# Row maxima of two heads in one instruction, put on rows by a VectorE block transpose

## The diff under test

A step still makes four score tiles, but those of two heads alternate: two tiles of the same query rows go to the two halves of one tensor of two banks, and one VectorE instruction takes both maxima. There are two such tensors, four banks in place of three; the bank `misc` is gone. The causal units visit the query tiles in the order 0, 3, 1, 2. ScalarE takes the high part from `neg_max` before the transpose, VectorE the low part, and one VectorE transpose of 32x32 blocks (128x32, bfloat16) turns both. Each maximum then lies in four pieces of 32 elements on four groups of partitions, and eight DMAs per group of heads (two parts, four pieces) take them to the two rows, all of them after the transpose.

```diff
@@ -51,7 +51,8 @@
 LEAD = 6
 PV_AT = 1
 TURN_AT = 2
-SQ_BUFS, SK_BUFS, PT_QUADS, VB_BUFS = 3, 2, 2, 3
+SQ_PAIRS, SK_BUFS, PT_QUADS, VB_BUFS = 2, 2, 2, 3
+PAIR_ORDER = ((0, 1, 2, 3), (0, 3, 1, 2))
 QUADS = NG * NT
 TOKENS = B * S
 CHOICES = 2
...
@@ -184,7 +185,8 @@
         vb = [sb(f"vb{i}", [P, NT, KVH, STRIP]) for i in range(VB_BUFS)]
         neg_max = sb("neg_max", [P, NG, GH * NT])
-        max_rows = sb("max_rows", [GH * NT, NG, 2, P], BF16)
+        max_parts = sb("max_parts", [P, NG, 2, GH * NT], BF16)
+        max_rows = sb("max_rows", [P, NG, BLOCK], BF16)
         probs = sb("probs", [P, PT_QUADS, GH, S])
         turned = sb("turned", [P, 2, S // BLOCK, BLOCK])
         rec = sb("rec", [P, 2, S // BLOCK])
...
@@ -198,10 +200,10 @@
-        score_q = [ctx.enter_context(nc.psum_tensor(f"score_q{i}", [P, S], F32)) for i in range(SQ_BUFS)]
+        score_q = [ctx.enter_context(nc.psum_tensor(f"score_q{i}", [P, 2, S], F32)) for i in range(SQ_PAIRS)]
+        q_banks = [t[:, i, :] for t in score_q for i in range(2)]
         score_k = [ctx.enter_context(nc.psum_tensor(f"score_k{i}", [P, S], F32)) for i in range(SK_BUFS)]
         pv = ctx.enter_context(nc.psum_tensor("pv", [P, S], F32))
-        misc = ctx.enter_context(nc.psum_tensor("misc", [P, S], F32))
         side = ctx.enter_context(nc.psum_tensor("side", [P, S], F32))
         first_consts = [(ident[:], "ident"), (bd_q, "bd_q"), (bd_k, "bd_k")]
...
@@ -253,7 +255,7 @@
         base_spilled, normed_spilled = sem("base_spilled"), sem("normed_spilled")
         score_ready, max_done = sem("score_ready"), sem("max_done")
-        max_t_ps, max_hi_done, max_lo_done = sem("max_t_ps"), sem("max_hi_done"), sem("max_lo_done")
+        max_hi_done, max_lo_done, max_turned = sem("max_hi_done"), sem("max_lo_done"), sem("max_turned")
         max_row_in = [sem(f"max_row_in{g}") for g in range(NG)]
         exp_ready, exp_done, pv_quads = sem("exp_ready"), sem("exp_done"), sem("pv_quads")
         pv_turned, rec_done, scaled, o_paired = sem("pv_turned"), sem("rec_done"), sem("scaled"), sem("o_paired")
...
@@ -316,6 +319,11 @@
         def left_over(beside, last):
             return [f for at in sorted(beside) if at > last - 1 + 2 / 4 for f in beside[at]]
+
+        def q_tile(c, j, i):
+
+            s = NT * (j % 2) + i
+            return j // 2 * 2 + s % 2, PAIR_ORDER[is_b(c)][s // 2]
         def behind(j, lag, c):
...
@@ -475,9 +483,12 @@
                         cc, g = found
                         for i, row in enumerate(MAX_ROWS):
-                            wait(sp, (max_hi_done, max_lo_done)[i], cc * NG + g + 1)
-                            sp.dma_start(stacks(cc)[0][row:row + 1, GH * g:GH * (g + 1), :],
-                                         max_rows[:, g, i, :]).then_inc(max_row_in[g], 16)
+                            wait(sp, max_turned, cc * NG + g + 1)
+                            rows = stacks(cc)[0][row:row + 1, GH * g:GH * (g + 1), :]
+                            for a in range(P // BLOCK):
+                                at = a * BLOCK + i * GH * NT
+                                sp.dma_start(rows.rearrange("p h (i a r) -> p (h i) a r", a=P // BLOCK, r=BLOCK)[:, :, a, :],
+                                             max_rows[at:at + GH * NT, g, :]).then_inc(max_row_in[g], 16)
                     for f, piece in beside.get(j, ()):
                         f(piece)
...
@@ -759,13 +770,15 @@
                             wait(act, exp_ready, cc * TILES + n + 1)
                             nc.scalar.activation(probs[:, e % PT_QUADS, i, q0:S], score_k[n % SK_BUFS][:, q0:S],
                                                  ACT.Exp, scale=SCALE[is_b(cc)]).then_inc(exp_done, 1)
+                        found = group_behind(j, GH, c)
+                        if found and i == 0:
+
+                            cc, g = found
+                            wait(act, max_done, cc * PAIRS + (g + 1) * GH * NT // 2)
+                            wait(act, max_turned, (cc - 1) * NG + g + 1)
+                            nc.scalar.activation(max_parts[:, g, 0, :], neg_max[:, g, :], ACT.Copy).then_inc(max_hi_done, 1)
                         for f, piece in after_tile(beside, j, i):
                             f(piece)
-                    if found := group_behind(j, GH, c):
-
-                        cc, g = found
-                        wait(act, max_t_ps, cc * NG + g + 1)
-                        nc.scalar.activation(max_rows[:, g, 0, :], misc[0:GH * NT, 0:P], ACT.Copy).then_inc(max_hi_done, 1)
                 for f, piece in left_over(beside, j):
                     f(piece)
...
@@ -1019,13 +1032,26 @@
             def run(c, beside):
                 for j in steps(c, beside):
                     for i in range(NT):
-                        if is_unit(c) and j < QUADS:
-                            g, h, n = j // GH, j % GH, j * NT + i
-                            width = P * (i + 1) if is_b(c) else S
-                            wait(dve, score_ready, c * TILES + n + 1)
-                            nc.vector.tensor_reduce(neg_max[:, g, h * NT + i:h * NT + i + 1],
-                                                    score_q[n % SQ_BUFS][:, 0:width], AX.X, ALU.max,
+                        if is_unit(c) and j < QUADS and i % 2:
+                            pair = (j * NT + i) // 2
+                            h, t = q_tile(c, j, i)
+                            width = P * (t + 1) if is_b(c) else S
+                            wait(dve, score_ready, c * PAIRS + pair + 1)
+                            nc.vector.tensor_reduce(neg_max[:, h // GH, (h - 1) % GH * NT + t:h % GH * NT + t + 1:NT],
+                                                    score_q[pair % SQ_PAIRS][:, :, 0:width], AX.X, ALU.max,
                                                     negate=True).then_inc(max_done, 1)
+                        found = group_behind(j, GH, c)
+                        if found and i == 1:
+
+                            cc, g = found
+                            wait(dve, max_hi_done, cc * NG + g + 1)
+                            nc.vector.tensor_tensor(max_parts[:, g, 1, :], neg_max[:, g, :], max_parts[:, g, 0, :],
+                                                    ALU.subtract).then_inc(max_lo_done, 1)
+                        if found and i == 2:
+                            cc, g = found
+                            wait(dve, max_lo_done, cc * NG + g + 1)
+                            nc.vector.transpose(max_rows[:, g, :], max_parts[:, g, :, :].rearrange("p i n -> p (i n)")
+                                                ).then_inc(max_turned, 1)
                         found = group_behind(j, LEAD + NT, c)
                         if found and i == TURN_AT:
...
@@ -1166,14 +1186,6 @@
                 return next(m for m in range(n - 1, -TILES, -1) if (m + TILES * (m < 0)) % banks == n % banks) + 1
             def run(c, beside):
-
-                def max_rows_out(j):
-
-                    if found := group_behind(j, GH, c):
-                        cc, g = found
-                        wait(pe, max_done, cc * TILES + (g + 1) * GH * NT)
-                        wait(pe, max_lo_done, cc * NG + g)
-                        nc.tensor.transpose(misc[0:GH * NT, 0:P], neg_max[:, g, :], ident[:]).then_inc(max_t_ps, 1)
                 for j in steps(c, beside):
                     if c == 0 and j == FIRST_HEADS:
...
@@ -1187,16 +1199,18 @@
                     for i in range(GH):
                         if is_unit(c) and j < QUADS:
-                            n = j * NT + i
-                            width = P * (i + 1) if is_b(c) else S
-                            wait(pe, max_done, c * TILES + bank_read(n, SQ_BUFS))
-                            ins = nc.tensor.matmul(score_q[n % SQ_BUFS][:, 0:width],
-                                                   stacks(c)[0][0:ROWS_MAX, j, i * P:(i + 1) * P],
-                                                   stacks(c)[1][0:ROWS_MAX, kv(c, j), 0:width], start=True, stop=not is_b(c))
+                            pair = (j * NT + i) // 2
+                            h, t = q_tile(c, j, i)
+                            width = P * (t + 1) if is_b(c) else S
+                            bank = score_q[pair % SQ_PAIRS][:, i % 2, :]
+                            wait(pe, max_done, c * PAIRS + pair + 1 - SQ_PAIRS)
+                            ins = nc.tensor.matmul(bank[:, 0:width], stacks(c)[0][0:ROWS_MAX, h, t * P:(t + 1) * P],
+                                                   stacks(c)[1][0:ROWS_MAX, kv(c, h), 0:width], start=True, stop=not is_b(c))
                             if is_b(c):
-                                ins = nc.tensor.matmul(score_q[n % SQ_BUFS][:, width - P:width], ident_bf[:], mask_qk[:],
+                                ins = nc.tensor.matmul(bank[:, width - P:width], ident_bf[:], mask_qk[:],
                                                        start=False, stop=True)
```

(27 more changed lines are left out.)

## What the kernel has to compute

```python
# cross attention, units 0 to 3 (one batch each)
energy = jnp.einsum('nqhd,nkhd->nhqk', q, k)
energy = jnp.where(mask == 0, -1e20, energy)
attn = jax.nn.softmax(energy / jnp.sqrt(E), axis=-1)
out = jnp.einsum('nhql,nlhd->nqhd', attn, v).reshape(N, S, H * D)
...
# causal attention, units 4 to 7 (one batch each)
scores = jnp.einsum('bqhd,bkhd->bhqk', q, k) * scale
scores = jnp.where(causal[None, None], scores, jnp.finfo(scores.dtype).min)
probs = jax.nn.softmax(scores, axis=-1)
attn = jnp.einsum('bhqk,bkhd->bqhd', probs, v).reshape(B, S, NH * HD)
```

## Where the time went without the edit

| | before |
|---|---|
| median of 3 runs | 850.65 us |
| the profiled execution | 852.12 us |
| its span | 850.3 us |
| TensorE busy | 704.2 us (83%) |
| TensorE weight loads busy | 420.0 us (49%) |
| VectorE busy | 520.0 us (61%) |
| ScalarE busy | 397.0 us (47%) |
| GpSimd busy | 274.7 us (32%) |
| VectorE busy, 240 to 330 us | 77.5 of 90 us |
| TensorE busy, 240 to 330 us | 82.6 of 90 us |

### Its profile

The page is one execution under the profiler, slowest core; times in us unless marked ns, Lnnn a source line. Parts: engine busy times, 40 slices in busy tenths (PEclk is TensorE's granted clock), DMA queues, the critical chain, the costliest instruction groups (busy, mean ns, idle before and its releaser), DMA issues. The chain is left out here.

```text
span 850.3 us, 13946 instructions
## 1 busy us (share of the span) xinstructions
PE 704.2 (83%) x4696; PEld 420.0 (49%) x4697; DVE 520.0 (61%) x1174; ACT 397.0 (47%) x708; POOL 274.7 (32%) x362
## 2 busy tenths in 40 slices
PE   0376989789989989979988888874199999999992
PEld 0221322323322323544544444533199999999992
DVE  2456887589889987778777775734623333333330
ACT  1223767356656656645555454530334444444430
POOL 3333344122322412312221201201435555555542
PEclk9756999999999999999999998975589999999997
DMA  8699336611820620623845613421013322223321
GB/s 146 217 313 262 129 117 170 180 50 32 241 71 3 182 79 2 181 82 110 234 144 169 169 57 125 153 72 50 13 34 51 50 45 49 47 47 50 50 38 19
DMA packets 48287, 89.91 MB, mean 106 GB/s; under 512 B 9208, under 2 KB 33788, under 8 KB 47072
## 3 DMA queue, kind: packets, MB, share of 16 engines
q1 hardware_dynamic: 34346, 63.66, 26.1%
q0 software_dynamic: 10944, 22.97, 12.6%
q10 hardware_dynamic: 2948, 2.66, 1.2%
HBM read 54.86 MB, written 34.15 MB: 105 GB/s over the span
## 5 line engine op out<-in xcount | busy, mean ns | idle before, releaser
L760 ACT ACTIVATE probs<-score_k 128x512 f32<-128x512 f32 (+3 forms) x512 | 248.0, 515 | 219.4 <-PE score_k L1209 109.9
L1026 DVE TENSOR_REDUCE neg_max<-score_q 128x1 f32<-128x512 f32 (+3 forms) x512 | 280.4, 580 | 91.7 <-PE score_q L1197 50.1
L1209 PE MATMUL score_k<-w 99*128 99x512 bf16 (+3 forms) x384 | 140.2, 365 | 18.6 <-DMA w<-max_rows 15.2
L1193 PE MATMUL score_q<-w 97*128 97x512 bf16 (+3 forms) x384 | 145.0, 380 | 12.4 <-DVE neg_max L1026 12.3
L1437 PE MATMUL up<-h_t,up_weights 128*128 128x128 f32 x1248 | 148.3, 278 | 0.0
L1437 PEld LDWEIGHTS up<-h_t,up_weights 128*128 128x128 f32 x1248 | 145.2, 195 | 0.1
L1193 PEld LDWEIGHTS score_q<-w 97*128 97x128 bf16 x384 | 38.6, 101 | 111.1 <-DVE neg_max L1026 75.5
L1556 DVE TENSOR_TENSOR g_t<-up,silu 128x512 f32<-128x512 f32 x39 | 27.0, 692 | 103.0 <-ACT silu L1474 103.0
L1468 ACT ACTIVATE up_weights<-w 128x2048 f32 x39 | 74.4, 1911 | 14.7 <-issue 10.1
L1381 POOL DMA_INDIRECT out<-y,rows_o x39 | 62.6, 1604 | 49.8 <-DVE y L1562 48.9
L1474 ACT ACTIVATE silu<-up 128x512 f32<-128x512 f32 x39 | 23.3, 597 | 112.7 <-PE up L1437 112.7
(11 more groups left out here) (188 smaller groups left out, 798.2 us busy)
## 6 DMA issues: line engine op xcount, KB each, us to landing
w<-in_w POOLq DMA_DIRECT2D x24, 512.0 KB, 5.1
w<-ka_d SPq DMA_DIRECT2D x3, 1536.0 KB, 12.3
w<-qa_d SPq DMA_DIRECT2D x3, 1536.0 KB, 11.9
x<-in_x SPq DMA_DIRECT2D x8, 512.0 KB, 7.1
ka_d<-w SPq DMA_DIRECT2D x4, 768.0 KB, 3.6
qa_d<-w SPq DMA_DIRECT2D x8, 384.0 KB, 5.8
qb_d<-w SPq DMA_DIRECT2D x8, 384.0 KB, 3.3
w<-qb_d SPq DMA_DIRECT2D x2, 1536.0 KB
```

Of the source, the lines that this page charges most:

```text
L760: nc.scalar.activation(probs[:, e % PT_QUADS, i, q0:S], score_k[n % SK_BUFS][:, q0:S], ACT.Exp, scale=SCALE[is_b(cc)]).then_inc(exp_done, 1)
L1026: nc.vector.tensor_reduce(neg_max[:, g, h * NT + i:h * NT + i + 1], score_q[n % SQ_BUFS][:, 0:width], AX.X, ALU.max, negate=True).then_inc ...
L1193: ins = nc.tensor.matmul(score_q[n % SQ_BUFS][:, 0:width], stacks(c)[0][0:ROWS_MAX, j, i * P:(i + 1) * P], stacks(c)[1][0:ROWS_MAX, kv(c, ...
L1209: ins = nc.tensor.matmul(score_k[n % SK_BUFS][:, q0:S], stacks(cc)[1][0:ROWS_EXP, kv(cc, h), kt * P:(kt + 1) * P], stacks(cc)[0][0:ROWS_EX ...
```

## Forecast, written ahead of the run

The prediction took VectorE and TensorE to wait for each other in the attention units, VectorE being the busier. Added wait of 38 us less 23 us saved gave +15 us, so 865 us, between 838 and 892.

## On the chip

| | before | after |
|---|---|---|
| median, 4 runs each | 850.67 us | 934.33 us |
| span of the profiled execution | 850.3 us | 931.2 us |
| TensorE waits for the rows of maxima (matmuls) | 22.8 us, 13 times | 103.1 us, 32 times |
| TensorE busy in its matmuls | 704.2 us | 726.9 us |
| granted TensorE clock, mean | 0.916 | 0.887 |

What follows compares the result with a forecast made beforehand.

Steps and rivals of the forecast that it cites:

- Saved work: In the attention units, 256 pair maxima for 512 single ones and no TensorE transposes would save 20 to 25 us.
- Landing of the last row: Eight DMA issues per group on the SyncE queue would land the last row 5.8 us after the block transpose.
- Wait per group: Key-side matmul would wait about 2.4 us for the row, 2 us more than before, 64 us in 32 groups.
- How much of the wait reaches the end: VectorE would still have up to two pairs to read, 1.1 us each, so about 60% counts, 38 us.

## Review

### Why the prediction was wrong

The kernel became 83.7 us slower (850.7 to 934.3 us). The forecast was 15 us slower (865 us, 838 to 892), so the direction was right and the size far off.

The main cause is the number of DMAs that carry the row maxima: eight per group of heads in place of two, issued one behind the other on the SyncE queue at 0.59 us each. In the group looked at, the last row lands 6.1 us after the VectorE transpose. TensorE stands for the rows 103.1 us in all, 22.8 us before the change. With eight DMAs put into the kernel before, its pieces and packets unchanged, it took 970.4 us in one run, 120 us more; with the changed kernel's pieces sent in four DMAs the time was 827.0 us, 107 us less than with eight.

- Saved work, forecast at 20 to 25 us (fewer and wider maxima, no TensorE transpose and no stop before it): the total is right. With the rows of maxima unused on both sides, so that nothing waits for them, the change is worth 829.0 - 804.7 = 24.3 us.
- Landing of the last row, forecast at 5.8 us after the transpose, as eight issues of 0.51 us and a landing of 1.7: 6.1 us in the group looked at. This is close in part by luck. The landing counts from the start of its own issue, so only seven issues stand ahead of it, and one started every 0.63 us: 7 x 0.63 + 1.7 = 6.1 us. With the 0.51 us of the forecast seven would give 5.3.
- Wait per group, forecast at 2.4 us, 2 us more than before (its own times, 308.3 less 305.7, give 2.6): 103.1 / 32 = 3.2 us, 2.5 us more than before. That term was 64 us and measured 80. In the group looked at the row landed later (308.8 us) and TensorE came to the matmul earlier (305.4); that the missing stop for its transpose brought it there earlier is likely and not shown.
- How much of the wait reaches the end, forecast at 60% or 38 us, because VectorE would still have two pairs to read: this is the step that failed. VectorE read for 0.7 us of a 3.45 us stop and then stood 3.83 us, as its next pair needed a tile that TensorE makes behind the waiting matmul. With single maxima and eight DMAs it stood as well, 3.52 us beside a stop of 3.50. With the rows unused and no wait for them, the kernel before got back 21.8 us of its 22.8 of waiting, the changed one 129.6 us for 103.1. So the added 80 us reach the end whole. The forecast had called VectorE the busier of the two; from 240 to 330 us of the trace before, TensorE was busy for 82.6 of 90 us and VectorE for 77.5.
- The clock, not in the forecast at all: with the wait gone the changed kernel was 129.6 us faster, 26.5 us more than TensorE had stood. In the group looked at the granted clock is 1.00 before the stop and 0.50 (1.2 GHz, not 2.4) in the 3.2 us behind it. With twelve throwaway matmuls ahead of each wait the clock stayed at 1.00 there and at 0.931 on average in place of 0.887, TensorE's other matmuls took 41 us less busy time, and the kernel took 916.1 us, 18 us less in spite of the added work. That the clock is at work is shown by this; that it makes up all of the 26.5 us is inferred, as they are what is left over.

The corrected sum: 80.3 us of wait, 26.5 us for the clock, less 24.3 us saved, is 82.5 us, against 83.7 us measured. It is no independent test: two of its terms come from the same two runs without the wait, and it closes because the kernel before got back nearly all of its own wait there.

The Trainium skill, "TensorE: Matmul & The Clock Gate", section "HAM oscillation — how this bites in real kernels", describes a loop whose DMA waits let the clock drop, so that the work behind each wait starts at half rate. The clocks of 1.00 and 0.50 around the stop agree, and so does the run that kept TensorE at work.

What stays open: how the 26.5 us divide between slower matmuls and the time in which VectorE and ScalarE stand behind them, and why the clock fell behind 24 of the 32 stops and not behind the others. Spreading the eight issues over two queues was not tried.

### What to carry to other kernels

Count DMAs as instructions of the queue that issues them: a small one cost 0.5 to 0.6 us of that queue here whether it carried 4, 16 or 32 pieces, and when a consumer waits for the last of n, it waits for n - 1 issues and one landing, as the landing (1.7 us) counts from the start of the issue. A layout that saves 24 us but needs six more DMAs per group made the kernel 84 us slower, and merging the two parts of each block (one slice of 32 partitions in place of two of 16) turned it into a gain of 24 us over the kernel before.

A wait of an engine that works in order is covered only by what the others can finish without its next instruction: look at which operand they need next, not at how many buffers are full. And price a longer stop of TensorE above its length, from windows at both sides of a stop that the trace already has. Here the kernel before showed it: behind a stop of 5.2 us its clock was 0.50 over the next 3 us.

### What the runs showed of the hardware

- The issue of a small DMA on the SyncE queue has a nearly fixed price: medians of 509 ns (16 rows of 256 bytes), 573 ns (4 rows of 256 bytes), 589 ns (16 pieces of 64 bytes) and 611 ns (32 pieces of 64 bytes).
- A stop of 3.5 us was followed by a granted clock of 0.50 over 3.2 us, though TensorE was busy 3.17 us of them; the same stop filled with matmuls for 2.8 us was not, at the same DMA load beside it. The length of the stop alone doesn't tell: with four DMAs one of 1.2 us was followed by 0.53 over 3.2 us, and in the changed kernel one of 2.8 us by 1.00.
- One VectorE maximum over two banks of 512 columns takes 1216 ns on average, two single ones 2 x 677 = 1354 ns, 138 ns more. Back to back the gain is smaller, as durations overlap: three pairs in a row took 3.44 us and six single ones 3.65 us, 70 ns per pair. Over the kernel VectorE was busy 23.0 us less in 256 pairs.
